# Self-attention statistics: TensorE's turns of keys, queries and shifted queries moved ahead of the step's second unit

## What was changed

For the self-attention alone, the turns of a step are issued right behind the scores and the first unit, ahead of the sums of an even step and ahead of the second unit. The cross-attention, which shares the function, keeps the old order. The instructions of the other engines and their order are not touched.

```diff
@@ -1647,6 +1647,9 @@
                         last.then_inc(scores_ready, 1)
                     if now:
                         last_unit.then_inc(turned_scores, 1)
+                    if own_kv:
+                        for i, kind, js in turns.get(n, []):
+                            turn_chunk(i, kind, js)
                     for i, g, part in sums_at.get(n, []):
                         if part:
                             sums(i, g, part)
@@ -1658,8 +1661,9 @@
                     for i, g, part in sums_at.get(n, []):
                         if not part:
                             sums(i, g, part)
-                    for i, kind, js in turns.get(n, []):
-                        turn_chunk(i, kind, js)
+                    if not own_kv:
+                        for i, kind, js in turns.get(n, []):
+                            turn_chunk(i, kind, js)
                     if own_kv and FILL_STEPS[0] <= n < FILL_STEPS[1]:
                         P.keep_warm(pe, WARM_FILL)
```

## The program it belongs to

```python
q = fq_sym(x @ Wq); k = fq_sym(ctx @ Wk); v = fq_sym(ctx @ Wv)      # ctx = x here: 8 x 256 x 320
# 20 heads of 16
scores = jnp.einsum('bhnd,bhmd->bhnm', q, k) * dh ** (-0.5)
w = jax.nn.softmax(scores, axis=-1)
w = fq_zero(w)          # delta = max(w over everything) / 255
out = jnp.einsum('bhnm,bhmd->bhnd', w, v)
```

## Where the time went without the edit

| | us |
|---|---|
| time, median of 3 runs | 918.23 (915.53 to 976.02) |
| the profiled execution | 915.52 |
| its span, slowest core (core 3) | 913.7 |
| spans of the 8 cores | 908.1 to 913.7 |
| busy in the span: TensorE | 805.2 (88%) |
| VectorE | 500.7 (55%) |
| ScalarE | 442.5 (48%) |
| GpSimd | 197.8 (22%) |

### Profiler output for the unedited kernel

The page is one execution under the profiler, slowest core; times in us unless marked ns, Lnnn a source line. Parts: engine busy times, 40 slices in busy tenths (PEclk is TensorE's granted clock), DMA queues, the critical chain, the costliest instruction groups (busy, mean ns, idle before and its releaser), DMA issues. The chain is left out here.

```text
span 913.7 us, 15511 instructions; the slowest of 8 cores (908.1 to 913.7 us)
## 1 busy us (share of the span) xinstructions
PE 805.2 (88%) x5634; PEld 474.7 (52%) x5634; DVE 500.7 (55%) x989; ACT 442.5 (48%) x951; POOL 197.8 (22%) x392
## 2 busy tenths in 40 slices
PE   6998999999989998998788988989888899679886
PEld 5554643333344444444445466656656566456663
DVE  5566488888353788885877633135344314341622
ACT  1221358888855677771267852106707120580450
POOL 1003355665250010010766310010010001001000
PEclk9998999999985799999999989999999998699997
DMA  7500000000000000000700003020052315000000
GB/s 184 133 1 1 0 2 2 3 1 2 2 0 1 2 1 1 1 1 1 253 1 2 1 1 114 0 92 1 1 170 83 128 26 151 11 1 1 1 1 14
DMA packets 10441, 31.80 MB, mean 35 GB/s; under 512 B 2816, under 2 KB 6432, under 8 KB 9728
## 3 DMA queue, kind: packets, MB, share of 16 engines
q1 hardware_dynamic: 9792, 29.34, 10.3%
q10 hardware_dynamic: 576, 1.48, 0.6%
HBM read 30.48 MB, written 0.33 MB: 34 GB/s over the span
## 5 line engine op out<-in xcount | busy, mean ns | idle before, releaser
L1750 DVE TENSOR_REDUCE max_all<-units 128x4 f32<-128x1024 f32 (+1 forms) x120 | 143.9, 1200 | 25.4 <-PE units L1584 13.9
L1720 ACT ACTIVATE l0s_statistics_E<-units,scalars 128x512 f32<-128x512 f32 x160 | 105.3, 690 | 20.5 <-PE units L1601 19.3
L2060 ACT ACTIVATE l0s_apply_E<-units,scalars 128x1024 f32<-128x1024 f32 x80 | 87.7, 1115 | 30.2 <-PE units L1950 29.8
L2148 DVE TENSOR_SCALAR l0s_apply_E_int<-l0s_apply_E 128x1024 bf16<-128x1024 f32 x80 | 57.7, 722 | 37.9 <-ACT l0s_apply_E L2060 36.0
L1601 PE MATMUL units<-l0s_statistics_shifted,arena 32*128 32x256 bf16 x320 | 59.5, 271 | 9.0 <-ACT l0s_statistics_E L1720 8.9
L1200 PE MATMUL units<-l0s_wqkv_sb,project_turned 128*128 128x320 f32 x192 | 59.8, 455 | 2.5 <-DVE project_turned L1032 1.4
L1720 ACT ACTIVATE l0c_statistics_E<-units,scalars 120x512 f32<-120x512 f32 x80 | 50.5, 685 | 22.5 <-PE units L1598 22.4
L1614 PE MATMUL units<-l0s_statistics_E,l0s_statistics_ones 128*32 128x256 f32 x640 | 50.9, 391 | 0.7 <-ACT l0s_statistics_E L1720 0.4
L1200 PEld LDWEIGHTS units<-l0s_wqkv_sb,project_turned 128*128 128x128 f32 x192 | 35.6, 196 | 22.2 <-issue 8.2
L538 ACT ACTIVATE arena<-units,l_bias 128x104 f32<-128x104 f32 (+2 forms) x112 | 36.6, 390 | 15.1 <-DVE l_bias L595 15.1
L169 PE MATMUL units<-ident_sb 128*128 128x128 f32 x228 | 31.8, 293 | 12.3 <-DMA ident_sb<-in_ident 4.4
(11 more groups left out here) (392 smaller groups left out, 1632.7 us busy)
## 6 DMA issues: line engine op xcount, KB each, us to landing
arena<-in_l0f_w SPq DMA_DIRECT2D x1, 3840.0 KB, 14.6
weights<-in_l1f_w SPq DMA_DIRECT2D x1, 3840.0 KB, 15.0
x_sb<-in_x SPq DMA_DIRECT2D x1, 1600.0 KB, 14.0
arena<-in_l0f_w SPq DMA_DIRECT2D x1, 1600.0 KB, 17.8
weights<-in_l1f_w SPq DMA_DIRECT2D x1, 1600.0 KB, 18.1
arena<-in_l_wo SPq DMA_DIRECT2D x1, 1600.0 KB, 8.6
l0s_wqkv_sb<-in_l0s_wqkv ACTq DMA_DIRECT2D x3, 480.0 KB, 9.1
x_sb<-in_x SPq DMA_DIRECT2D x3, 320.0 KB, 4.5
```

The costliest lines, as they stand in the source:

```text
L1720: nc.scalar.activation(E[0:key_parts, m % E_UNITS, 0:cols], exp_bank(m)[0:key_parts, 0:cols], ACT.Exp, scale=S[0:key_parts, SCORE:SCORE + ...
L1750: nc.vector.tensor_reduce(G.max_all[:, i * HALVES:(i + 1) * HALVES, AT_ONCE * p:AT_ONCE * (p + 1)] .rearrange("p t h -> p h t"), scores_of ...
L2060: nc.scalar.activation(E[0:kk, n % BUFFERS], unit(n)[0:kk, :, 0:KT * N], ACT.Exp, scale=S[0:kk, SCORE:SCORE + 1]).then_inc(exp_ready.sem, 1)
L2148: nc.vector.tensor_scalar(E_int[0:kk, n % BUFFERS].rearrange("p a n -> p (a n)"), E[0:kk, n % BUFFERS].rearrange("p a n -> p (a n)"), MAGI ...
```

## Measured

Slower: a run takes 2.7% more time than it did.

| | us |
|---|---|
| time before, median | 917.03 |
| time after, median of 6 executions | 948.44 (938.56 to 957.40) |
| ratio, 95% interval | 1.0272 (1.0224 to 1.0319): slower |
| the profiled execution after | 946.72 |
| its span, slowest core (core 2) | 944.9 |

What follows compares the result with a forecast made beforehand. Engine hand-overs were taken to bound the self-attention statistics: 2.3 us lost and 0.55 gained make 1.75 a batch, 11.4 over six full batches and about 0.9 in the last, giving 929.6; less some 2 for slack, 927 us, range 916 to 934.

Steps and rivals of the forecast that it cites:

- The account by pairs of steps: Self-attention statistics: pair costs 2.40 us plus max(T_even, 0.61) + T_odd before, T_even + max(T_odd, 0.61) after.
- turns (transposes) in the even steps: Statistics: lose their cover, 0.11 us in steps 6 and 7, 0.33 in 8/9 and 0/1, 0.22 in 2/3.
- the keys' turn in step 5: Statistics, each batch: turn hidden in the second unit's wait for its bank, gaining 0.55 us.
- some 2 taken off for slack: Whole forecast: some 2 us subtracted for slack that other waits may have swallowed already.
- step 6 waits 0.5: Statistics: step 6's turn waits about 0.5 us for VectorE, whose 1.22 us maximum precedes its 0.69 us copy.
- step 7 waits 0.7 beyond the wait that was there: Statistics: step 7's turn waits for ScalarE's copy of step 6's turn, 0.7 us beyond the bank wait.
- The phase ends in a maximum shared by all cores: End of the self-attention statistics: maximum shared by all cores, so the phase's loss reaches the kernel's end.

## Afterwards

### Why the prediction was wrong

The forecast was 927 us, with at most 934; the kernel took 948.4, and 938.6 in its shortest execution. The main cause of the outcome is TensorE's clock. The new order leaves more and longer bare waits on TensorE in the self-attention statistics (waits in which it has nothing to do), and there its granted clock, 1.00 before on every core, falls to 0.50 (1.2 GHz, the lower of the two levels) for 3 to 34 us at a time. With idle matmuls put into three of those waits of each batch, and the order and the length of a batch as they were, the clock stayed at 1.00 and the kernel took 925.0 us. So 23 of the 31 us between the medians are lost clock, and the order's own waits are the other 8, or 9.7 by the length of the phase. By the three executions behind the ratio (mean 941.7 us) it is about 17 of 25 us. The clock's share varies with the execution: 13.6 us in the shortest one, and up to 32.4 in the longest (957.4), each against 925.0. Only the one of 946.7 us has a trace, in which the slowest core lost 23.5 us to the clock, all in this phase; that the others lost theirs there too is likely and not shown.

- *The account by pairs of steps: turns (transposes) in the even steps no longer fit into a wait that was there anyway, and the keys' turn in step 5 now does.* Right. At full clock a batch took 17.65 us in place of 16.32. Forecast were 1.75 us more a batch, measured are 1.33. For the whole phase 11.4 us were forecast and, with some 2 taken off for slack, 9.4; measured are 9.7 (155.4 us in place of 145.7). That the sum comes so close is partly luck. Six batches at 1.33 are 8.0, where 10.5 were forecast, and the last one took 1.7 more, where 0.9 was forecast. With step 5's turn moved alone the batch became 0.52 us shorter, forecast 0.55, and the kernel took 914.5 us.
- *All turns go through one buffer, which is now asked for earlier: step 6 waits 0.5, step 7 waits 0.7 beyond the wait that was there.* Right in kind, both too large. Step 6's turn started 0.54 us behind its step's scores where 0.32 is the shortest, so it waited 0.2 us. Step 7's turn waited 1.05 us bare for ScalarE's copy of the turn before; moved alone it cost 0.42 us a batch where 0.48 would follow from the 0.7, and put back alone it gave 0.28. Together this is about the difference between 1.75 and 1.33.
- *The step that failed: every term was priced as if TensorE kept its full speed.* The sum held each wait for its own length and put the loss of clock at nothing, without a reason, although the kernel before spends idle matmuls on keeping the clock elsewhere, under names like keep_warm. Before, TensorE was busy for 98.75 of 108 us in this phase (126 to 234 us, core 0). By the new order, while still at full clock, it was busy for 36.72 of 44 us (126 to 170 us, core 4), and its longest wait was 1.05 us. Then, from 172 us, the clock fell. On core 0, busy for 61.22 of 74 us, it held until 207 us. The Trainium skill, in TensorE: Matmul & The Clock Gate, section "A second HAM failure mode: psum-queue depth-cycling", tells of a kernel in which short idle times between groups of matmuls make the clock swing between the half and the full rate. This trace agrees, with stretches of 0.50 and of 1.00 in turn on core 2.
- *Which waits did it.* In the profiled execution all 19 falls of the clock between 126 and 250 us begin 0.3 to 2.1 us behind the 1.05 us wait of step 7's turn. That turn alone is not enough: moved by itself it waited only 0.6 us, the clock stayed at 1.00, and the kernel took 920.2 us. Nor is it needed, it seems: with all the others moved and step 7's alone put back the kernel took 931.4 us, from 925.5, with the clock whole in the statistics, to 935.2, with one core at a lower mean clock than the others. By TensorE's own waits in the traces a batch had about 1.3 us of bare idle time before, 1.5 with step 7's turn alone moved, 2.2 with it alone put back and 2.6 with all moved. How the single waits of 0.65 us in steps 1 and 3 weigh against the 1.05 us in step 7 was not tried.
- *The phase ends in a maximum shared by all cores.* Wrong, and harmless for the forecast loss, which is the same on every core. Each core computes all eight batches, and the maximum is shared among its own partitions. Cores don't wait for each other: one left the phase at 266.0 us and another at 286.4, and they ended 19.5 us apart. So the time is that of the core that lost the clock most, in the profiled execution 178.9 us for the phase where the best had 160.1. In the execution of 957.4 us one core took 955.6, at a mean clock of 0.898, and the other seven 925.4 to 934.4. This fits the spread of 19 us between the executions.
- *Range and chances.* With the clock left out, the range ended at 934, and 0.09 for slower by over 2% was too little. The time moved the way that was forecast, by some three times as much: 31 us between the medians, against 9.

### What to carry to other kernels

A reordering that adds bare waits to a TensorE that is nearly always busy has two prices: the waits, which an account of the hand-overs gives to some tenths of a microsecond, and the clock, which here cost more than twice as much on the slowest core of the traced execution (23.5 us beside 9.7) and struck some cores and some executions more than others. Price the second where the stage stands at a clock of 1.00 with little idle time to give away, and widen the range upwards. When work moves ahead, look at who must first give back the buffer it writes: one buffer between two engines' copies turns an early issue into a wait; step 5's turn, which fell into a wait that was there already and whose buffer was long free, gained 0.52 us a batch when moved alone.

### What the runs showed of the hardware

- Short idle times are enough: on a core that was busy for 36.72 of 44 us no wait that the trace shows was longer than 1.05 us before the clock fell to 0.50. All 19 falls between 126 and 250 us, on eight cores, came 0.3 to 2.1 us behind a wait of 1.05 us, and the stretches at 0.50 lasted 3 to 34 us.
- With the clock at 0.50 a batch took up to 23.00 us in place of 17.65. TensorE showed itself busier (14.12 of 15 us on core 2, against 12.4 to 12.7 in stretches of core 4 at full clock), so the busy share alone hides the loss; instructions in a stretch, 112 against 164 to 170, show it.
- Idle matmuls in the waits, 1.16 us of them in step 7, cost nothing measurable: the period stayed 17.65 us, and the clock stayed at 1.00 on all cores.
